# Delta stage: another order of the work in every engine's round

## The edit

No operation is added, removed or resized. VectorE: the sum into x of item r-3 goes ahead of the sum of the squared outputs; gate 0's product goes ahead of the inverse root; the three key products are placed between the links of the root instead of behind it; the key sums go ahead of the query sums; gates 1 and 2 both come after solve step 0, and `finish` after them. ScalarE: the x rows are scaled first in the round; the copy of turned h goes behind silu 0, the copy of turned o behind silu 2; the squares of item r-1 are taken between the second and the third tile of the projection. GpSimd: the row factors of h go ahead of the weighted values. TensorE: gate 0 follows the turn of x, gates 1 and 2 the turn of h; then come the turn of o, the output product, the projection and the down product.

```diff
+            def key_product(n, s_):
+                if item(n):
+                    k = qkv[n % 2][:, :, P:2 * P]
+                    m = C - 1 - s_
+                    nc.vector.tensor_tensor(prod[:, KK_AT[s_]:KK_AT[s_] + m], k[:, s_ + 1:],
+                                            k[:, s_:s_ + 1].to_broadcast([P, m, P]), ALU.mult)
...
-                dve_rsqrt(root[:, lo:hi], root_in[:, lo:hi], root_tmp[:, lo:hi])
+                y, v, t = root[:, lo:hi], root_in[:, lo:hi], root_tmp[:, lo:hi]
+                at = mark(nc.vector.tensor_scalar(t.bitcast(I32), v.bitcast(I32), 1, None, ALU.logical_shift_right))
+                key_product(n, 0)
+                nc.vector.wait_ge(dve_chain, at)
+                at = mark(nc.vector.tensor_scalar(y.bitcast(I32), t.bitcast(I32), -1.0, RSQRT_MAGIC, ALU.mult, ALU.add))
+                key_product(n, 1)
+                nc.vector.wait_ge(dve_chain, at)
+                for k in range(3):
+                    at = mark(nc.vector.scalar_tensor_tensor(out=t, in0=y, scalar=-0.5, in1=y, op0=ALU.mult, op1=ALU.mult))
+                    if k == 0:
+                        key_product(n, 2)
+                    nc.vector.wait_ge(dve_chain, at)
+                    link(nc.vector.tensor_tensor(t, t, v, ALU.mult))
+                    link(nc.vector.scalar_tensor_tensor(out=y, in0=t, scalar=1.5, in1=y, op0=ALU.add, op1=ALU.mult))
...
             for r in ROUNDS:                       # VectorE
                 if item(r):
                     sum_squares(r)
-                if item(r - 1):
-                    sum_outputs(r - 1)
-                if item(r) or item(r - 1):
-                    head_factors(r)
                 if item(r - 3):
                     nc.vector.wait_ge(D5["wd_done"], r - 2)
                     add_psum(r - 3, 2)
-                if item(r):
-                    query_coefs(r)
+                if item(r - 1):
+                    sum_outputs(r - 1)
+                if item(r - 2):
+                    gated(r - 2, 0)
+                if item(r) or item(r - 1):
+                    head_factors(r)
                 if item(r - 1):
                     scale_outputs(r - 1)
                 if item(r):
+                    key_sums(r)
                     key_factors(r)
+                    query_coefs(r)
                     key_coefs(r)
-                    solve(r, 0)
                 if item(r - 1):
                     nc.vector.wait_ge(D5["wo_done"], r)
                     add_psum(r - 1, 1)
                 if item(r):
-                    solve(r, 1)
-                if item(r - 2):
-                    gated(r - 2, 0)
-                if item(r):
-                    solve(r, 2)
+                    solve(r, 0)
                 if item(r - 2):
                     gated(r - 2, 1)
+                    gated(r - 2, 2)
                 if item(r):
+                    solve(r, 1)
+                    solve(r, 2)
                     late_outputs(r)
                 if item(r - 3, LAST):
                     finish(r - 3)
-                if item(r - 2):
-                    gated(r - 2, 2)
...
                 for t in range(C):                 # ScalarE, project(n)
+                    if t == 2 and item(n - 2):
+                        nc.scalar.wait_ge(D5["u_ready"], u_at("out", n - 2))
+                        squares("x", n - 2)
...
             for r in ROUNDS:                       # TensorE
                 if item(r - 2):
                     turn("x", r - 2)
+                    gated(r - 2, 0)
                 if item(r + 1):
                     turn("h", r + 1)
+                if item(r - 2):
+                    gated(r - 2, 1)
+                if item(r - 2):
+                    gated(r - 2, 2)
                 if item(r - 1):
                     turn("o", r - 1)
-                if item(r - 2):
-                    gated(r - 2, 0)
...
-                if item(r - 2):
-                    gated(r - 2, 1)
                 if item(r + 1):
                     project(r + 1)
                 if item(r - 2):
-                    gated(r - 2, 2)
                     down(r - 2)
```

More of the change, by code:

```diff
@@ L1469, in sum_outputs, with mark @@
                 link(nc.vector.tensor_reduce(mso, osq.rearrange("p (t h k) -> p t h k", t=C, k=DK), AX_X, ALU.add))
+            def mark(ins):
+                chain_at["dve"] += 1
+                ins.then_inc(dve_chain, 1)
+                return chain_at["dve"]
+            def key_product(n, s_):
[4 more added lines that the diff above has]
+                                            k[:, s_:s_ + 1].to_broadcast([P, m, P]), ALU.mult)
             def head_factors(n):
@@ L1500, in query_coefs, with key_sums @@
                                         ).then_inc(D5["coef_ready"], 1)
+            def key_sums(n):
+                link(nc.vector.tensor_reduce(coef[:, n % 2, 0:6], hk(prod[:, 0:6]), AX_X, ALU.add))
             def key_coefs(n):
[L1503 to L1509, removed]
                 nc.vector.wait_ge(D5["h_ready"], 2 * n + 2)
@@ L1657, in delta_act @@
             for r in ROUNDS:
+                if item(r - 2):
+                    scale_rows("x", r - 2, D5["xh2_ready"])
                 if item(r - 1):
@@ L1660, in delta_act @@
                 if item(r - 2):
-                    scale_rows("x", r - 2, D5["xh2_ready"])
                     copy_cols(h2T, "x", r - 2, "r2w")
[L1663 to L1666, removed]
                 if item(r + 1):
@@ L1677, in delta_act @@
                     silu(r - 2, 0)
+                if item(r + 1):
+                    copy_cols(hT, "h", r + 1, "r1w")
+                if item(r - 2):
                     silu(r - 2, 1)
+                if item(r - 2):
+                    silu(r - 2, 2)
+                if item(r - 1):
+                    copy_cols(oT, "o", r - 1, "onorm")
                 if item(r + 1):
                     project(r + 1)
-                if item(r - 1):
+                elif item(r - 1):
                     nc.scalar.wait_ge(D5["u_ready"], u_at("out", r - 1))
                     squares("x", r - 1)
-                if item(r - 2):
-                    silu(r - 2, 2)
         def delta_pool():
@@ L1720, in outputs @@
                 plink(nc.gpsimd.tensor_tensor(o, spread(n, KQ_AT[0], C), u[:, 0:1].to_broadcast([P, C, H, DK]), ALU.mult))
[L1721 to L1724, removed]
                 nc.gpsimd.wait_ge(D5["step_ready"], (C - 1) * n + 1)
@@ L1735, in delta_pool @@
                     query_products(r)
+                if item(r + 1):
+                    factors("h", r + 1)
+                if item(r - 3, LAST):
+                    factors("f", r - 3)
+                if item(r):
                     weighted_values(r)
                     outputs(r)
[L1738 to L1742, removed]
                 if item(r - 1):
```

## The program it belongs to

```python
def step(S, inps):                       # over the 4 tokens of a group
    qi, ki, vi, bi = inps
    pred = jnp.einsum('bhkv,bhk->bhv', S, ki)
    S = S + bi[..., None, None] * ki[..., :, None] * (vi - pred)[..., None, :]
    o = jnp.einsum('bhkv,bhk->bhv', S, qi)
    return (S, o)
...
for l in range(2):
    h = rmsnorm(x, norm1_w[l])
    x = x + delta_attn(h, Wq[l], Wk[l], Wv[l], Wb[l], Wo[l], onorm_w[l])
    h = rmsnorm(x, norm2_w[l])
    g, y = jnp.split(h @ Wg[l], 2, axis=-1)          # 352 columns each
    x = x + silu(g) * y @ Wd[l]
x = rmsnorm(x, final_norm_w)
```

## Baseline

| | |
|---|---|
| median of 3 runs | 856.1 us |
| profiled execution, its span | 862.02 us, 860.2 us |
| PE, DVE, ACT, POOL busy | 70%, 58%, 40%, 38% of the span |
| one round where all five items are present (start of gate 2's product to the next) | 24.0 us (635.90 to 659.90) |
| last rounds' end, the last sum into x | 743.42 us |
| VectorE from L1476 to the end of the root (L222) in that round | 638.34 to 642.91 |
| scale of the outputs, sums of the query products, sums of the key products | 0.68, 1.48, 0.95 us |
| each gate's product on VectorE; add of a product from PSUM | 0.69; 0.68 us |
| a turn on TensorE, its copy on ScalarE, a silu | 1.12, 0.69, 0.60 us |
| a gate's matmuls (L1789 and L1790 together) | 3.4 us at the lower clock, 1.7 us at the higher |
| granted TensorE clock, 640 to 660 us | 0.82 of full speed |

### One profiled run, no edit

One profiled execution on the slowest core, in us unless ns is written; L12 is line 12 of the kernel. 1 busy time (PEld: TensorE's weight loads), 2 busy tenths in 40 slices (PEclk: granted clock), 3 DMA queues, 4 the chain that ended last, 5 costly groups with the idle time before them and its releaser, 6 DMA issues.

```text
span 860.2 us, 11336 instructions
## 1 busy us (share of the span) xinstructions
PE 601.3 (70%) x3348; PEld 472.4 (55%) x3348; DVE 494.8 (58%) x1405; ACT 346.8 (40%) x952; POOL 328.6 (38%) x425
## 2 busy tenths in 40 slices
PE   5188887287881887870499983457777757479997
PEld 4177776244781777760366971234445435246697
DVE  5745333646557343336776355987777783477532
ACT  2034434144730444341367504345445533146750
POOL 3167766561421677664200014553444431250000
PEclk9999999559995899995699997567887787759999
DMA  7821111300062111114400000000000000130001
GB/s 207 254 85 54 52 45 44 107 1 0 28 204 90 44 54 50 45 43 153 146 1 1 1 1 0 1 1 0 1 0 1 0 0 1 35 112 1 1 1 50
DMA packets 41247, 41.21 MB, mean 48 GB/s; under 512 B 5123, under 2 KB 30372, under 8 KB 41188
## 3 DMA queue, kind: packets, MB, share of 16 engines
q1 hardware_dynamic: 36196, 30.25, 11.4%
q0 software_dynamic: 4992, 10.23, 3.9%
HBM read 30.11 MB, written 10.35 MB: 47 GB/s over the span
## 4 chain that ended last, share of the span: by engine, by line
PE 40%; DVE 24%; POOL 16%; issue 8%; DMA 6%; ACT 5%; DVEq 0%; SPq 0%; ACTq 0%; POOLq 0%
POOL expert_outs L488 7%; POOL arena L484 6%; DMA arena<-expert_rows,arena 4%; PE bank L1336 3%; PE bank L1267 3%; PE bank L1346 3%; PE bank L503 2%; PE bank L504 2%; PE bank L505 2%; PE bank L1789 2%; PE bank L1259 2%; PE bank L1790 2%; PE bank L561 2%; PE bank L1797 2%; PE bank L920 2%
## 5 line engine op out<-in xcount | busy, mean ns | idle before, releaser
L469 ACT ACTIVATE arena<-bank,arena 128x128 f32<-128x128 f32 x312 | 89.2, 368 | 157.8 <-PE bank L561 157.8
L484 POOL DMA_INDIRECT arena<-expert_rows,arena x78 | 77.4, 992 | 73.4 <-DVE arena L389 50.3
L488 POOL DMA_INDIRECT expert_outs<-arena x78 | 79.5, 1019 | 43.2 <-DVE arena L413 22.7
L561 PE MATMUL bank<-arena 128*128 128x128 f32 x624 | 88.7, 288 | 1.4 <-DVE arena L401 0.7
L571 PE MATMUL bank<-arena 128*128 x624 | 86.0, 283 | 0.0
L561 PEld LDWEIGHTS bank<-arena 128*128 128x128 f32 x624 | 80.4, 201 | 2.7 <-DVE arena L401 2.3
L401 DVE COPY arena<-arena 128x644 f32 x78 | 43.1, 553 | 64.3 <-DVE arena L413 52.7
L571 PEld LDWEIGHTS bank<-arena 128*128 128x128 f32 x624 | 78.6, 198 | 0.4
L255 POOL TENSOR_SCALAR rs<-mv 128x4 f32<-128x4 f32 x28 | 6.6, 235 | 167.9 <-DVE mv L239 167.9
L553 PE MATMUL bank<-ident,arena 128*128 128x128 f32 x78 | 25.7, 330 | 47.7 <-DMA arena<-expert_rows,arena 45.5
L413 DVE TENSOR_TENSOR arena<-bank,arena 128x128 f32<-128x128 f32 x78 | 22.7, 291 | 58.5 <-PE bank L571 58.0
(11 more groups left out here) (279 smaller groups left out, 1477.3 us busy)
## 6 DMA issues: line engine op xcount, KB each, us to landing
arena<-in_L_ffn_w_dram SPq DMA_DIRECT2D x56, 256.0 KB, 4.5
expert_rows<-XH SPq DMA_DIRECT2D x16, 256.0 KB, 5.0
arena<-expert_outs SPq DMA_DIRECT2D x8, 512.0 KB, 6.3
arena<-expert_rows,arena POOLq DMA_INDIRECT x78, 2.5
expert_outs<-arena POOLq DMA_INDIRECT x78, 2.3
X<-in_L_attn_x_dram SPq DMA_DIRECT2D x4, 256.0 KB, 3.3
arena<-in_L_ffn_b_dram SPq DMA_DIRECT2D x16, 64.0 KB, 5.2
wraw<-in_L_ffn_w_dram SPq DMA_DIRECT2D x4, 256.0 KB, 7.1
```

The source lines that it names most:

```text
L469: nc.scalar.activation(hf[:, j % 2, m * P:(m + 1) * P], bank[j % 2][:, m * P:(m + 1) * P], ACT.Gelu, bias=wcur[:, j % 3, CH + m:CH + m + 1 ...
L484: nc.gpsimd.indirect_dma_start(xg[:, j % 4, :], None, xrows[k], rows_of(j, rows_in)).then_inc(S[f"got{j % 4}"], 16)
L488: nc.gpsimd.indirect_dma_start(yrows[k], rows_of(j, rows_i), yo[:, j % 4, :], None).then_inc(S[f"put{j % 4}"], 16)
L561: ins = nc.tensor.matmul(bank[j % 2][:, m * P:(m + 1) * P], wcur[:, j % 3, m * P:(m + 1) * P], xgT[:, j % 2, :], start=True, stop=True)
```

## On the chip

Change in run time: -2.6%.

The kernel after takes 833.51 us (median of 4 runs, 830.54 to 834.55) against 855.78 us before: the ratio is 0.974, 95% interval 0.970 to 0.978. The profiled executions are single ones, with spans of 860.2 and 828.8 us. Their difference of 31.4 us is more than the change made: the one of before ended its last rows of the norm that feeds the delta stage (L293) at 519.60 us, the one of after at 512.15 us, and up to there both programs are the same. I call this the stage: 224.5 us before, 200.5 us after.

What follows compares the result with a forecast made beforehand. A loop from VectorE through TensorE's down product and gate 0 was to bound full rounds at 21.6 us instead of 24.0. Savings of 14, 6 and 2 us sum to 22 us: 834 us, range 823 to 846.

Steps and rivals of the forecast that it cites:

- 14 us for the full rounds: Delta stage, rounds 2 to 7: six full rounds, each 2.4 us shorter than the present 24.0 us.
- 6 us for the last ones: Last rounds: final rows (2.5 us) between gates 1 and 2 held the down product back; up to 7.5 us, 6 counted.
- 2 us for the first: Rounds 0 and 1: hidden key products give about 2 us.
- The change takes both waits away: VectorE, full round: waits of 3.7 us for gate 2's silu and 1.3 us for the output product both go.
- The new loop closes through the down product: From gates 1 and 2 through down product 4.6, turn of x, copy, gate 0's matmuls and silu: 8.7 us.
- The size of the loop, 21.6 us a round: Full round: 12.9 us on VectorE plus 8.7 us from the down product to gate 0's silu, 2.4 us less.
- The root block, 4.6 us: Term of VectorE's 12.9 us in a full round: inverse root block at 4.6 us.
- The sums, factors and coefficients, 3.7 us: Term of VectorE's 12.9 us in a full round: key sums, factors, query sums and coefficients at 3.7 us.
- The down product, 4.57 us: First term after VectorE's part of the loop: down product at 4.6 us, taken from the profile before.
- The key products partly hide: VectorE: key products (1.1 us) partly hide between the root's links; about 2 us gained in rounds 0 and 1.
- The final rows no longer hold back the down product: Last rounds: final rows, 2.5 us three times, leave the place between gates 1 and 2; 6 us counted.
- The strongest way to the other side: Gate 0 at lower clock (3.4 us), later down product, squares delaying keys: round over 24.3 us, kernel 860 us; slower 0.04.

## Looking back

### Why the prediction was right, and where its steps were not

**Outcome.** Forecast were 834 us and 22 us off; measured were 833.5 us and 22.3 us. The forecast summed 14 us for the full rounds, 6 us for the last ones and 2 us for the first. Measured in the delta stage of one traced execution each, it is 18.0 us over the five rounds from item 2 to item 7 (the forecast had 12 us for five), 8.5 us behind, which holds item 7's own round too, and 2.4 us lost in the first rounds. The number is that good because these errors cancel, which is luck.

**Main cause.** Three moves together shorten the loop that a full round makes from 24.0 to about 21 us: the gates' order, the squares of x inside the projection (with the rows of x scaled first on ScalarE), and the sum into x of item r-3 ahead of the root. Put on the kernel before one after the other, they gave 875.4, 857.5 and 838.0 us, from 855.8; the last is a ratio of 0.981, some 16 of the 22 us. The first alone costs 20 us, the first two come out level, and only with the third does the gain appear. Gates 1 and 2 then run on TensorE while VectorE computes the root, so that neither the turn of the outputs nor the down product has to wait behind them; x is ready for gate 0 when the projection ends.

With the key products put into the root as well, the kernel took 841.5 us, a ratio of 0.985 (0.980 to 0.989). The step from there to the full change, 0.974 (0.970 to 0.978), is clear of noise and worth some 9 us. In it the outputs are scaled ahead of the query sums (1.48 us) and no longer behind them, so scaling ends 5.2 us after gate 0's product began instead of 6.6 us. Scaling stands at the head of the chain through TensorE, so this fits; but GpSimd's row factors, solve step 0 and the silu of gate 0 moved in the same step, and no run moved the scaling alone.

**"The change takes both waits away, since gate 2 is multiplied before the outputs are turned."** It did: 3.7 us of wait for gate 2 are gone and 1.27 us for the output product became 0.42. But the reason given was incomplete. With the gates' order alone VectorE waited 7.1 us for gate 0 and the kernel took 875.4 us; the forecast named neither the place of the squares nor the early sum as a condition. With the gates' order taken out of the full change the kernel took 866.8 us, so it is necessary as well. That kernel also copied the turned outputs behind silu 0, where the kernel before has the copy first, and this put a gap of 1.3 us a round ahead of the output product. Less some 9 us for it, an estimate, the gain is still gone.

**"The new loop closes through the down product."** This step failed. It was the order within TensorE's list that suggested it. In its place the chain of the kernel after goes from the scaled outputs through their turn, the output product and the projection to the squares of x, the scaled rows, the turn of x and gate 0. With the squares of x put back behind the projection and nothing else changed, the wait for gate 0 grew from 2.6 to between 3.5 and 4.6 us and the kernel took 849.6 us, so this path binds. The down product ended at 620.4 us, just ahead of the turn of x at 620.7, so it is close behind.

**The size of the loop, 21.6 us a round.** Measured: 20.3 us, and 20.2 us in the round from 605.15. The forecast had 12.9 us from gate 0's product to the end of gates 1 and 2 and 8.7 us from there to the next gate 0; measured were 11.3 and 8.9 us. Three terms were taken from rows that carried something the new order removes. The root block, 4.6 us, had three small instructions of 0.68, 0.75 and 0.50 us in it that now take 0.18, 0.17 and 0.17 us; the block is 3.8 us even with the key products inside. The sums, factors and coefficients, 3.7 us, took 2.8 us, as one factor instruction (L1495 before, L1520 after) fell from 1.05 to 0.19 us. The down product, 4.57 us, took 2.84 us at the higher clock. Against that, it began 1.1 us after gates 1 and 2 were multiplied, because TensorE still had matmuls of the projection to do, a wait that the forecast left out. The wait ahead of gate 0, forecast at 3 us, was 2.6 us.

The slow instructions of before ran beside GpSimd's query products (L1703) and, L1495, beside its outputs (L1720) (start us, us; before):

```profile
636.50 1.20 DVE L1464 TENSOR_REDUCE gsm<-arena 128x64 f32<-128x1024 f32 x1
...
636.74 3.33 POOL L1703 TENSOR_TENSOR arena<-arena 128x512 f32<-128x512 f32 x4
...
638.34 0.68 DVE L1476 SCALAR_TENSOR_TENSOR gsm<-gsm 128x32 f32<-128x32 f32 x1
638.94 0.75 DVE L1480 TENSOR_SCALAR gsm<-gsm 128x32 f32<-128x32 f32 x1
639.61 0.50 DVE L1481 TENSOR_SCALAR gsm<-gsm 128x32 f32<-128x32 f32 x1
...
645.27 1.37 POOL L1720 TENSOR_TENSOR XH<-coef,arena 128x512 f32<-128x512 f32 x1 [1.00 <-DVE coef L1499]
645.64 1.05 DVE L1495 TENSOR_TENSOR gsm<-gsm 128x32 f32<-128x32 f32 x1
```

With the query products held back until gate 0's product, such instructions were slow again and the kernel after took 851.9 us.

**"The key products partly hide, 2 us in rounds 0 and 1."** This failed in both directions. The stretch of the first rounds became 2.4 us longer. Of that, 1.4 us lie ahead of the first item's keys and belong to the traced execution, whose clock was 0.50 there instead of 0.74. Round 0 took 17.5 instead of 15.7 us and round 1 took 17.4 instead of 18.2 us. Round 0 is longer because the second item's query products start earlier and meet the late outputs (after):

```profile
536.28 3.63 POOL L1727 TENSOR_TENSOR arena<-arena 128x512 f32<-128x512 f32 x4
536.50 1.24 DVE L1545 TENSOR_TENSOR arena<-arena 128x128 f32<-128x128 f32 x1
537.77 1.10 DVE L1554 TENSOR_TENSOR arena<-coef,arena 128x256 f32<-128x256 f32 x1
```

In a full round of the same kernel L1545 on one tile takes 0.29 us and L1554 0.42 us. In the full rounds, taking the products out of the root made the kernel 845.3 us, 12 us slower, though they last only 1.25 us a round. Put into a kernel with the three main moves only, they changed 838.0 to 841.5 us, a difference within the noise.

**"The final rows no longer hold back the down product, 6 us."** The trace agrees: they are gone from the chain, and from item 7's start to the end it is 51.2 us instead of 59.7. That stretch also has item 7's own round in it, and no run moved the final rows alone, so their own share stays open.

**The strongest way to the other side** was gate 0 at the lower clock and the squares delaying the keys. The squares inside the projection did delay the keys by about 1.2 us, but what they take there they give back by having x ready. The clock rose from 0.79 to 0.92 in the full rounds. It is not the cause by itself: with the gates' order of before it was 0.93, and a round took 24.1 us. But a part of a round goes with it: in the kernel with the three moves, rounds at 0.84 took 21.5 to 21.9 us and rounds at 0.92 took 20.8 and 20.9 us.

### What to carry to other kernels

In a software pipeline over several in-order engines an order is worth what the loop through all of them is worth: a move that takes a wait away on one engine may cost 20 us until the two moves that feed it are made as well, so follow the new first instruction of a round back through every engine before pricing it. Price small VectorE instructions by their duration where GpSimd is idle, and look at what GpSimd will be doing where they go. Take durations of matmuls from rows at each level of the clock and work out the sum with both: here the down product took 4.57 or 2.84 us.

### What the runs showed of the hardware

VectorE and GpSimd hold each other up far beyond the size of the work. An instruction on 64 elements a partition took 0.19 us beside an idle GpSimd and 1.14 us beside its products of 512 elements, and four of those products took 4.01 us instead of 3.33 us. Reductions did not suffer: the sum of squares took 1.20 us beside the query products and 1.21 us with GpSimd idle. Nor did the sum of x and a PSUM bank, 0.68 us beside them. The Trainium skill, page "SBUF — State Buffer", section "Who interferes with whom", says that VectorE and GpSimd share one pair of ports that is locked for a whole instruction, that instructions of VectorE with two SBUF inputs and those in two-port modes (tensor_scalar among them) can meet it, and that reductions on trn2 never do. The trace agrees in which instructions were slow: TENSOR_SCALAR, SCALAR_TENSOR_TENSOR and TENSOR_TENSOR with both inputs in SBUF, and not TENSOR_REDUCE or the sum with one input in PSUM. It does not show the lock at every meeting: a GpSimd instruction on 4 elements a partition (1.06 us, from 618.40 in the kernel after) left a TENSOR_TENSOR of VectorE that began at 618.62 at its 0.42 us.

I had not expected that moving this overlap costs so much: holding GpSimd's query products back by some 6 us, with no operation added, cost 18 us of 833.5.
